# Attention and gated experts on eight cores: prologue work dealt anew between the engines, second keys projected ahead of the first scores, mixed weights copied ahead of two results

**Trace summary.** How to read it: one execution, slowest core, us unless ns; L and a number is a source line. 1 busy time by engine, 2 the same in 40 slices (tenths; PEclk the granted TensorE clock), 3 DMA queues, 4 the chain that set the end, 5 groups by cost and what they waited for, 6 DMA issues and landing times.

```text
span 58.7 us, 2660 instructions; the slowest of 8 cores (55.9 to 58.7 us)
## 1 busy us (share of the span) xinstructions
PE 50.3 (86%) x1124; PEld 34.8 (59%) x1124; DVE 42.2 (72%) x128; ACT 35.1 (60%) x81; POOL 21.8 (37%) x48
## 2 busy tenths in 40 slices
PE   1990999999999999998999997998999996997400
PEld 0310755475767585675776892873898895886200
DVE  1761452879999999996999985989689369451530
ACT  0870432698579965999847979953950545743000
POOL 4896006487000699993930005000004050391000
PEclk9999999999999999999999999999999999999996
DMA  0749996000000000000000000000000000022111
GB/s 0 106 94 251 307 273 225 1 0 0 11 0 0 11 6 0 11 0 6 11 0 11 0 0 0 11 0 0 11 0 0 0 11 0 0 86 94 55 67 67
DMA packets 2461, 2.53 MB, mean 43 GB/s; under 512 B 273, under 2 KB 2194, under 8 KB 2450
## 3 DMA queue, kind: packets, MB, share of 16 engines
q1 hardware_dynamic: 2162, 2.17, 13.6%
q10 hardware_dynamic: 288, 0.20, 1.1%
HBM read 1.84 MB, written 0.52 MB: 40 GB/s over the span
## 4 chain that ended last, share of the span: by engine, by line
PE 71%; DMA 8%; ACT 5%; DVE 4%; issue 4%; POOL 1%; ACTq 1%; DVEq 1%; POOLq 0%
PE ps_s L896 8%; DMA w_qk<-w_qk_dram 8%; PE ps_s L872 7%; PE ps_o L923 5%; PE ps_o L927 5%; PE ps_y L839 4%; PE ps_z L829 4%; PE ps_y L989 3%; ACT wT L471 3%; PE ps_x L820 3%; PE ps_x L847 3%; PE ps_s L1050 3%; PE ps_s L806 3%; PE ps_s L1068 3%; PE ps_o L955 2%
## 5 line engine op out<-in xcount | busy, mean ns | idle before, releaser
L640 DVE TENSOR_REDUCE s_top<-ps_s 128x16 f32<-128x1024 f32 x8 | 9.4, 1220 | 1.6 <-PE ps_s L872 1.6
L328 POOL TENSOR_TENSOR rstd<-var_eps,minus_half 128x2 f32<-128x2 f32 x4 | 2.8, 701 | 14.4 <-DVE var_eps L598 14.3
L446 ACT ACTIVATE qm<-qT,head_mask 128x256 f32<-128x256 f32 x16 | 6.8, 497 | 1.7 <-DVE qT L631 1.7
L896 PE MATMUL ps_s<-qm,kT 32*64 32x128 f32 x256 | 5.8, 280 | 0.3 <-issue 0.3
L471 ACT ACTIVATE wT<-ps_s 128x2048 f32<-128x2048 f32 x3 | 5.6, 1871 | 0.6 <-PE ps_s L907 0.6
L664 DVE RECIPROCAL rden<-ps_o 128x256 f32<-128x256 f32 x3 | 5.2, 1746 | 0.0
L313 POOL TENSOR_TENSOR rstd<-var_eps,minus_half 128x2 f32<-128x2 f32 x4 | 2.8, 712 | 6.2 <-DVE var_eps L598 6.1
L318 POOL TENSOR_SCALAR xn<-xt,mean_var,rstd 128x128 f32<-128x128 f32 x6 | 4.8, 812 | 0.4 <-POOL rstd L313 0.2
L872 PE MATMUL ps_s<-km,qT 32*64 32x256 f32 x128 | 4.5, 386 | 0.3 <-ACT wT L471 0.2
L896 PEld LDWEIGHTS ps_s<-qm,kT 32*64 32x64 f32 x256 | 3.6, 131 | 1.2 <-DVE s_top L640 0.7
L623 DVE TENSOR_SCALAR km<-kT,head_mask 128x256 f32<-128x256 f32 x12 | 3.6, 354 | 0.9 <-ACT kT L409 0.9
(11 more groups left out here) (170 smaller groups left out, 112.7 us busy)
## 6 DMA issues: line engine op xcount, KB each, us to landing
cT<-ctxT_dram SPq DMA_DIRECT2D x4, 128.0 KB, 4.7
out_dram<-res SPq DMA_DIRECT2D x4, 128.0 KB, 1.9
xt<-x_dram SPq DMA_DIRECT2D x3, 128.0 KB, 4.9
a_in<-a_dram SPq DMA_DIRECT2D x1, 256.0 KB, 4.4
bwT<-bwT_dram SPq DMA_DIRECT2D x1, 256.0 KB, 5.5
w_rest<-w_rest_dram SPq DMA_DIRECT2D x1, 132.5 KB, 4.8
w_qk<-w_qk_dram ACTq DMA_DIRECT2D x1, 129.0 KB, 4.6
xt<-x_dram ACTq DMA_DIRECT2D x1, 64.0 KB, 2.1
```

Of the source, the lines that this page charges most:

```text
L446: nc.scalar.activation(qm[:, :, j2, a, :], qT[p % 2][:].rearrange("p (b q) -> p b q", b=PART_B), ACT.Copy, scale=head_mask[:, j:j + 1]).th ...
L640: nc.vector.tensor_reduce(s_top[p % 2][:, t, :, 0:GROUP_HEADS], scores[:, :, t, :, :], AX_X, ALU.max).then_inc(s_max, 1)
L896: mm(s_bank(g)[SEQ * j2:SEQ * j2 + SEQ, :].rearrange("p (a q) -> p a q", a=GROUP_PAIRS)[:, :, SEQ * b:SEQ * b + SEQ], kT[p % 2][rows_of, S ...
```

**Timings so far.**

| | before |
|---|---|
| median of three runs | 60.31 us |
| the profiled execution, its own time | 60.5 us |
| its span, first to last instruction, slowest core | 58.7 us |
| spans of the eight cores | 55.9 to 58.7 us |
| granted TensorE clock, by core | 0.991 to 1.000 |
| busy: PE, DVE, ACT, POOL | 50.3, 42.2, 35.1, 21.8 us |
| chain that ended last: PE, DMA, ACT, DVE | 71%, 8%, 5%, 4% |

**Computes.**

```python
x = x + tanh(g_xattn) * attention(layernorm(x), ctx, ctx)   # 16 heads of 8, 64 tokens a batch, D = 128
x = x + tanh(g_ffn) * experts(layernorm(x))                 # 8 experts of rank 64, the best 2 for each batch

def attention(query, key, value):
    q, k, v = heads(query @ Wq + bq), heads(key @ Wk + bk), heads(value @ Wv + bv)
    scores = einsum('bhqd,bhkd->bhqk', q, k) / sqrt(8)
    return merge(einsum('bhqk,bhkd->bhqd', softmax(scores), v)) @ Wo + bo

def experts(x):
    gates = softmax over the two largest of x[:, 0, :] @ Wr.T, the others 0
    mid = einsum('blh,erh->belr', x, A)
    return x + einsum('be,belh->blh', gates, einsum('belr,ehr->belh', mid, Bw))
```

**Change tried.** The clearing of `vb[0]` reads a one-column tile, and `bw_diag` is cleared by ACT instead of POOL. DVE takes the first keys and ACT the first queries. TensorE projects the second keys ahead of the first `query_scores`, where two warm matmuls stood, and does `values(0)` right after them instead of after `q_projection(1)`. POOL normalises part 1 ahead of `centre_rows`, and makes `wo_g`, which DVE made; `normalise1(3)` and `statistics1(3)` come later. The semaphore of the two expert loads is split, and `sum_experts` stands ahead of the first `row_max`. At the end `take_second_mix` stands ahead of `result(LAST - 1)`, the statistics of a last tile are split off `last_residual`, and the last part is stored tile by tile from two queues.

```diff
-        warm = sb("warm", [P, TOK], BF16)
+        warm = sb("warm", [P, 1], BF16)
...
 (sync)
             load_c(sp, 0)
+            load_c(sp, 1)
             load_x(sp, 1)
-            load_c(sp, 1)
...
-            for p in range(PARTS):
+            for p in range(LAST):
...
+            sp.wait_ge(out_ready[LAST], PART_TILES)
+            store_last_tile(sp, 1)
+            sp.wait_ge(out_done, 16 * (PARTS + 1))
 (gpsimd)
-            pool.memset(bw_diag[:], 0.0).then_inc(bw_cleared, 1)
             rstd1_of(0)
-
-            pool.wait_ge(k_masked, GROUP_HEADS)
+            clear_centre_rows()
+            rstd1_of(1)
+            normalise1(1)
             centre_rows()
-            rstd1_of(1)
-            pool.wait_ge(xn_ready, PART_TILES)
-            normalise1(1)
             rstd1_of(2)
             normalise1(2)
+            gated_output_weights()
             add_bias(0)
             pool.memset(vb[1][:], 0.0).then_inc(vb_cleared[1], 1)
+            add_bias(1)
+            add_bias(2)
+            add_bias(3)
+            rstd2_of(0)
             rstd1_of(3)
             normalise1(3)
-            add_bias(1)
-            rstd2_of(0)
             pick_first_tokens(0)
-            add_bias(2)
-            add_bias(3)
 (scalar)
             order_weights(0)
-            take_keys(0)
+            clear(bw_diag[:].rearrange("p e c g h -> p (e c g h)"), bw_cleared)
             take_xnT(0)
+            take_queries(0)
             mask_queries(0)
             take_keys(1)
+            take_values(0)
             place_experts()
-            tanh_gates()
             take_xnT(1)
             take_topT(0)
+            tanh_gates()
             exp(0)
-            take_values(0)
...
-                if p == LAST:
-                    take_x1T(0)
...
                 if p < LAST:
+                    take_keys(p + 1)
                     take_xnT(p + 1)
-                    take_keys(p + 1)
...
                 exp(p)
+                if p == LAST - 1:
+                    take_x1T(0)
...
             take_first_mix()
+            act.wait_ge(out_ready[LAST], 1)
+            store_last_tile(act, 0)
 (vector)
             normalise1(0)
+            take_keys(0)
             mask_keys(0, range(GROUP_HEADS))
-            take_queries(0)
             statistics1(1)
+            sum_experts()
             row_max(0)
+            centre_experts()
             mask_keys(1, range(GROUP_HEADS))
-            centre_experts()
             take_queries(1)
-            gated_weights()
-            expert_mask()
+            gated_bias()
             statistics1(2)
-            statistics1(3)
...
                 statistics2(p - 1)
+                if p == 1:
+                    statistics1(3)
+                else:
+                    expert_mask()
...
             last_residual(0)
             gate_rows(1)
+            last_statistics(0)
             last_sums(1)
             own_gates(1)
             last_heads(1)
             last_residual(1)
+            last_statistics(1)
+            take_second_mix()
             result(LAST - 1)
-            take_second_mix()
             result(LAST)
 (tensor)
             if p >= 1:
                 pe.wait_ge(xnT_taken, p)
-            if p >= 2:
-                pe.wait_ge(v_taken, 4 * (p - 1))
+                pe.wait_ge(v_taken, 4 * max(p - 1, 1))
...
             keep_warm(WARM_START, ps_x[:])
+            keep_warm(1, ps_x[:], 256)
             spread_bias()
             k_projection(0)
-            keep_warm(2, s_bank(3))
+            keep_warm(1, s_bank(3))
             inputs_T(0)
             keep_warm(1, s_bank(3))
             keep_warm(1, s_bank(3), 256)
             q_projection(0)
-            keep_warm(2, s_bank(3))
+            k_projection(1)
             query_scores(0)
-            k_projection(1)
-            keep_warm(1, ps_z, 256)
+            values(0)
             set_up()
             inputs_T(1)
...
             q_projection(1)
-            values(0)
             expert_products(0)
             query_scores(1)
             for p in range(1, LAST):
                 times_v(p - 1)
+                k_projection(p + 1)
                 inputs_T(p + 1)
-                k_projection(p + 1)
```

More of the change, by code:

```diff
@@ L208, in block_attention_experts @@
         x_in, c_in = each(sem, "x_in", PARTS), each(sem, "c_in", PARTS)
-        w_qk_in, w_rest_in, rows_in, ab_in = sem("w_qk_in"), sem("w_rest_in"), sem("rows_in"), sem("ab_in")
+        w_qk_in, w_rest_in, rows_in, a_landed, bwT_landed = sem("w_qk_in"), sem("w_rest_in"), sem("rows_in"), sem("a_landed"), sem("bwT_landed")
         warm_ready, table_ready, consts, masks_ready = sem("warm_ready"), sem("table_ready"), sem("consts"), sem("masks_ready")
@@ L260, in x_landed, with store_last_tile @@
             return 32 if p == 0 else 16
+        def store_last_tile(q, t):
+            q.dma_start(chunk_cols(out_dram, LAST, PART_TILES * D)[:, D * t:D * t + D], res[LAST][:, t, :]).then_inc(out_done, 16)
         def load_c(q, p):
@@ L280, in _ @@
             load_c(sp, 0)
+            load_c(sp, 1)
             load_x(sp, 1)
-            load_c(sp, 1)
             sp.dma_start(w_rest[:], w_rest_dram).then_inc(w_rest_in, 16)
             sp.dma_start(rows[:], rows_dram).then_inc(rows_in, 16)
-            sp.dma_start(a_in[:].rearrange("p e d -> p (e d)"), a_dram).then_inc(ab_in, 16)
-            sp.dma_start(bwT[:].rearrange("p e c h -> p (e c h)"), bwT_dram).then_inc(ab_in, 16)
+            sp.dma_start(a_in[:].rearrange("p e d -> p (e d)"), a_dram).then_inc(a_landed, 16)
+            sp.dma_start(bwT[:].rearrange("p e c h -> p (e c h)"), bwT_dram).then_inc(bwT_landed, 16)
             for p in (2, 3):
@@ L289, in _ @@
                 load_c(sp, p)
-            for p in range(PARTS):
+            for p in range(LAST):
                 sp.wait_ge(out_ready[p], 1 if p < 2 else PART_TILES)
                 sp.dma_start(chunk_cols(out_dram, p, PART_TILES * D), res[p][:].rearrange("p t d -> p (t d)")).then_inc(out_done, 16)
-            sp.wait_ge(out_done, 16 * PARTS)
+            sp.wait_ge(out_ready[LAST], PART_TILES)
+            store_last_tile(sp, 1)
+            sp.wait_ge(out_done, 16 * (PARTS + 1))
         @block.gpsimd
@@ L324, in add_bias, with gated_output_weights @@
                 pool.tensor_tensor(xc[p][:], xt[p][:], c_all[:, None, :].to_broadcast([P, PART_TILES, D]), ALU.add).then_inc(xc_ready, 1)
+            def gated_output_weights():
+                pool.wait_ge(tg_ready, 1)
+                pool.wait_ge(w_rest_in, 16)
+                pool.tensor_scalar(wo_g[:], w_rest[:, WO:WO + D], tg[:, 0:1], 0.0, ALU.mult, ALU.add).then_inc(wo_ready, 1)
             def rstd2_of(p):
@@ L334, in pick_first_tokens, with clear_centre_rows @@
                                    ident[:, 0:P:SEQ][:, None, :].to_broadcast([P, PART_TILES, 2]), ALU.mult).then_inc(pick_ready, 1)
+            def clear_centre_rows():
+                pool.wait_ge(xn_ready, PART_TILES)
+                pool.memset(centre_hc[:], -1.0 / D).then_inc(hc_ready, 1)
             def centre_rows():
-                pool.memset(centre_hc[:], -1.0 / D).then_inc(hc_ready, 1)
                 pool.wait_ge(hc_ready, 1)
@@ L400, in order_weights, with clear, take_queries @@
                 copy(w_heads[:, n, :, :], w_qk[:, D * n:D * n + D].rearrange("p (r a) -> p a r", a=PAIRS), w_ordered)
+            def clear(dst, done):
+                copy(dst, warm[:].to_broadcast([P, CB * P]), done)
+            def take_queries(p):
+                act.wait_ge(q_filled, p + 1)
+                act.wait_ge(bias_taken, 1)
+                nc.scalar.activation(qT[p % 2][:], ps_z[:, 0:PART_TOK], ACT.Identity, bias=qk_bias[:, 0:1]).then_inc(q_taken, 1)
             def take_keys(p):
                 act.wait_ge(k_filled, p + 1)
-                if p == 0:
-                    act.wait_ge(bias_taken, 1)
                 if p >= 2:
@@ L421, in place_experts @@
             def place_experts():
-                act.wait_ge(ab_in, 32)
+                act.wait_ge(bwT_landed, 16)
                 act.wait_ge(bw_cleared, 1)
@@ L522, in _ @@
             copy(table_warm[:], warm[:, 0:1], table_ready)
-            copy(vb[0][:].rearrange("p m a c -> p (m a c)").rearrange("p (n c) -> p n c", n=2), warm[:, None, :].to_broadcast([P, 2, TOK]), vb_cleared[0])
+            clear(vb[0][:].rearrange("p m a c -> p (m a c)"), vb_cleared[0])
             act.wait_ge(w_qk_in, 16)
@@ L616, in take_bias, with take_keys @@
                 nc.vector.tensor_copy(qk_bias[:], ps_o[:, 300:302]).then_inc(bias_taken, 1)
+            def take_keys(p):
+                dve.wait_ge(k_filled, p + 1)
+                dve.wait_ge(bias_taken, 1)
+                nc.vector.tensor_scalar(kT[p % 2][:], ps_y[:, 0:PART_TOK], qk_bias[:, 1:2], None, ALU.add).then_inc(k_taken, 1)
             def mask_keys(p, heads):
@@ L626, in take_queries @@
                 dve.wait_ge(q_filled, p + 1)
-                if p == 0:
```

(14 more changed lines are left out.)

**Outcome.** Run time went down by 1.8%.

The kernel after takes 59.53 us (median of ten, 58.87 to 60.82) against 60.45 us for the one before in the same rounds: ratio 0.982, 95% interval 0.977 to 0.987, so about 1.1 us less. The ratio compares fast executions alone, as some executions of either kernel run in a slower state; the two medians take in both kinds. The forecast was 58.8 us in a range of 57.8 to 59.8 us, 1.5 us less.

What follows compares the result with a forecast made beforehand. TensorE was taken to bound the kernel nearly throughout, with DVE's row maxima and ACT's exponential closing each part's loop. Terms 0.4 + 0.9 + 0.2 = 1.5 us took 60.31 to 58.8 us; range 57.8 to 59.8.

Steps and rivals of the forecast that it cites:

- 0.4 us left of the prologue's gain: Prologue: about 1.0 us sooner start of query_scores(1), less 0.6 us given back by the later part 3.
- 0.9 us from the tail: Tail: last mixed weights copied ahead of two results; 0.61 us and the copy's own 0.34 go from the chain.
- 0.2 us from gates and store: Tail: gates ahead of a tile's statistics and a smaller last store give perhaps 0.2 us more.
- first maxima 0.4 us sooner: Prologue: one of two warm matmuls ahead of the first transposes goes, so first scores and maxima come about 0.4 us sooner.
- second part's scores 1.0 us sooner in all: Prologue: fewer warm matmuls and moved first values together start query_scores(1) about 1.0 us sooner.
- two warm matmuls as 0.85 us: Prologue: the two warm matmuls between first key projection and first transposes take 0.85 us on the chain.
- 0.6 us of the first values: After the first scores: first values, 0.61 us on the chain, move into time when TensorE waits for the maxima.
- The give-back: Middle: part 3's later statistics delay row_max(2), and its later normalisation delays transposes and key_scores(2); 0.6 us back.
- 0.5 us for DVE: Middle: part 3's statistics now precede row_max(2), where DVE has about 0.4 us to spare; that maximum loses about 0.5 us.
- strongest way to the other side: Middle: late part 3 stalls TensorE by the normalisation's whole 1.7 us, leaving 59.9 us; chance of within 2% 0.34.

Runs made afterwards that it cites:

- the kernel after with the longer start: Kernel after with 14 warm matmuls of 512 columns at the start instead of 7; 58.95 us against 60.39 for the kernel before, ratio 0.977.
- the kernel before with that start: Kernel before with 14 warm matmuls of 512 columns at the start instead of 7; 60.05 us, ratio 0.989 to the kernel before.

**Why the prediction was right, and which of its terms missed.**

The time was forecast at 58.8 us, 1.5 us less, and measured at 59.53 us, by the ratio of 0.982 1.1 us less: the right side and inside the range. Of the three terms of the sum (0.4 us left of the prologue's gain, 0.9 us from the tail, 0.2 us from gates and store) the tail came as forecast, and the first came with the other sign. That the total still lay inside the range is in part luck: the range allowed for 1.0 us either way, and the miss of the first term, about 0.6 us, was less.

**The main cause of the gain is the tail.** The forecast said that copying the last mixed weights ahead of two results takes 0.9 us off the chain. Shown: from the last gates to the last result the kernel takes 6.54 instead of 7.46 us on every core, and with that one line moved in the kernel before it takes 6.43 us, and the ratio is 0.983, 1.0 us less. That is nearly the whole of the net gain. The mechanism was the forecast one: the copy runs under the second-last outputs, and the last outputs wait 0.09 us for it where they waited 1.13 us. All the rest of the change together brought nothing that can be told from zero, as the whole change has the ratio 0.982.

**The perhaps 0.2 us for the gates and the smaller last store** came to about 0.1. The gates are ready 0.20 us sooner, but the statistics they overtook run behind them on DVE, and the stretch that follows is 0.11 us longer than where the copy alone was moved; that the statistics are the reason is read from the rows. The store in two halves gave nothing: from the last result to the end it is 2.56 us on the mean of the cores, against 2.47.

**The 0.4 us left of the prologue's gain turned into a loss.** The forecast put the first maxima 0.4 us sooner and the second part's scores 1.0 us sooner in all, and took 0.6 us off for part 3. Shown: from the bias matmul to the fourth row maxima the cores take 0.18 us longer on their mean, and 0.26 us longer with TensorE kept busy until the weights land in both kernels. Both the gain and what it gives back were mis-sized.

The gain before the first maxima holds at one of TensorE's two paces. The forecast read two warm matmuls as 0.85 us on a core at the 1.2 GHz pace and took off one of them. On the cores at that pace the first transposes do end 0.43 us sooner after the bias matmul (2.47 against 2.90 us). At 2.4 GHz such a matmul takes 0.22 us, and with TensorE kept busy from the start in both kernels they end 0.10 us sooner on six of the eight cores (1.37 against 1.47), as they wait for the normalised input; the first maxima then come 0.16 us sooner on the mean of the cores and 0.11 on those six. On the two fastest cores of the kernel after, the maxima also wait 0.35 and 0.66 us for the sum of the expert matrices, which the change put ahead of them and whose load has not landed; the forecast counted nothing for it. In all, the mean of the profiled cores is 0.29 us less, in ranges (5.24 to 6.65 and 4.82 to 6.89 us) that overlap nearly whole.

From the first to the second row maxima it takes 0.44 us less (7.60 against 8.04), not the 0.6 us of the first values. Before, the exponential of part 0 ended 0.49 us ahead of the second scores, which were held by the values and what follows them; now TensorE stands 0.20 us idle for that exponential, and it holds the scores.

**The give-back was right in kind and too small.** The forecast counted 0.6 us for the statistics of part 3 on DVE and its normalisation on GpSimd, each now late. Shown: row maxima 1 to 2 take 8.41 instead of 7.72 us and maxima 2 to 3 take 8.16 instead of 7.94, together 0.91 us. With the statistics alone put back they take 7.83 and 8.57 us, with statistics and normalisation put back 7.87 to 8.21 and 7.93 us, and the kernel took 58.61 us, 1.8 us less than before. So the two holds stand one behind the other, and removing the first only uncovers the second. What the forecast's 0.5 us for DVE left out: two key masks in the same stretch take 1.02 instead of 0.68 to 0.72 us, beside GpSimd's bias additions, which the change put there. In the kernel with statistics and normalisation put back the additions start behind these masks, and the masks take 0.66 to 0.68 us.

**What stays open.** The changes from the first maxima on sum to -0.56 us; the measured 1.1 us has an interval from 0.8 to 1.4, which also leaves open whether the kernel is faster by more or by less than 2%. The rest lies before the first maxima, where both the landing of the weights (4.1 to 6.2 us) and TensorE's pace differ from core to core and from execution to execution. Of it 0.16 us is shown at one pace; whether the new order also makes a good pace more frequent was not tried. The forecast's strongest way to the other side, a TensorE stalled by the normalisation's whole 1.7 us, did not come: the stall is 0.38 us, since most of the normalisation runs while TensorE still multiplies values and projects keys. With DVE's delay of the maxima removed it is 0.39 us.

**What to carry to other kernels.**

Before a step is moved later out of a stretch with slack, look at the list of the engine that it lands on and at every follower of it: here 0.9 us of statistics moved into a stretch where DVE had 0.4 us to spare, and a normalisation of 1.6 us hung on them, cost 0.91 us, where the other stretches from the first maxima on gained 1.56. The same goes for a step moved ahead that waits for a load: the sum of the expert matrices held the first maxima on the fastest cores. A copy that feeds the last matmuls goes ahead of results that feed only stores; one moved line was worth 1.03 us by itself, nearly the whole net gain of the change. And read a term such as "two warm matmuls, 0.85 us" on a fast core too, since the slowest core may run at half the pace.

**What the runs showed of the hardware.**

- TensorE's pace in the first microseconds differed from core to core, and keeping it busy evened it out. On the slowest core of the kernel after, TensorE stood idle for 1.93 us and then worked at the 1.2 GHz pace until 12.9 us: `query_scores` took 1.80 us there and 1.12 on six of the other cores. The granted clock read 1.00 all the while, so the pace has to be read from durations. Keeping TensorE busy until the weights were there made the stretch 4.33 us on all cores, and cost about as much in start. The length of the wait alone does not give the pace: in the kernel before, a core that waited 0.12 us took 6.65 us for the stretch, and with the copy alone moved a core that waited 1.25 us took 4.70.
- DVE's key masks slow down beside some of GpSimd's instructions. One of the four took 0.72 us in the kernel after with the longer start, while GpSimd's memset of 0.94 us ran; in the kernel before with that start all four took 0.35 us. The same query of both, on core 3 (duration in ns, least, median, most):

```profile
L652 DVE TENSOR_SCALAR km<-kT,head_mask x4: 333/342/722, 7.8 to 8.9; 128x256 f32<-128x256 f32 x4
```

```profile
L623 DVE TENSOR_SCALAR km<-kT,head_mask x4: 346/346/352, 7.5 to 8.3; 128x256 f32<-128x256 f32 x4
```

  The Trainium skill, "SBUF — State Buffer", section "Who interferes with whom", says that a VectorE `tensor_scalar` in a two-port mode and a GpSimd instruction exclude each other for a whole instruction. The trace agrees in that one mask alone is long, ending 0.15 us after the memset, and the other three are not; a mask of 0.76 us in the kernel after ends 0.15 us after a bias addition in the same way. It does not agree for GpSimd's normalisation: with the statistics and normalisation of part 3 put back, two masks took 0.36 and 0.37 us inside a normalisation instruction of 0.90 us. That these masks run in such a mode no run here shows.
